# A graph-and-experts layer: rows scaled in place, statistics in three batches, fewer gathers ahead of the graph stage, self-loops scaled item by item, and whole-row routing

### What does this kernel compute?

```python
xn = layernorm(x)
# graph: h, logits, softmax over the edges of each destination, weighted sum
xg = layer_norm(xn, ln1_g, ln1_b)
h = (xg @ W).reshape(N, HEADS, HEAD_DIM)
a_src, a_dst = einsum(h, att_src), einsum(h, att_dst)
e = leaky_relu(a_src[src] + a_dst[dst], 0.2)      # src, dst with self-loops appended
ee = exp(e - segment_max(e, dst)[dst])
agg = segment_sum(h[src] * (ee / segment_sum(ee, dst)[dst])[:, :, None], dst)
out = layer_norm(agg + xg @ W_res + bias, ln2_g, ln2_b)
g = out + gelu(out @ ffn_w1 + ffn_b1) @ ffn_w2 + ffn_b2
x = x + g + mixer(xn)
# experts: top 2 of 8
t = layernorm(x)
probs = softmax(t @ Wr + br); top_p, top_idx = top_k(probs, 2)
y[e] = gelu((norm(t) * ln_g[e] + ln_b[e]) @ W1[e] + b1[e]) @ W2[e] + b2[e]
x = x + sum over the two chosen experts of weight * y
```

### What does the change do?

In setup the scaled rows are written into the place of `side` instead of a ring of four tiles; the statistics come in three batches (5, 10 and 10 tiles) instead of five; the first batch is scaled ahead of the weights' head sums; the last table store is cut in two; the work on the edges' items moves ahead of the maxima; and two groups of rows are gathered instead of four, the other two at the head of the graph stage. In the graph stage the scaling of the nodes' own rows, two large operations between items 1 and 2 before, becomes one block's operation in each of the first 25 items, behind its logits. In routing all 25 normalized tiles have places of their own, in the space of the weights of experts 4 and up; the tokens are stored in five pieces instead of 25; the split of the first weights is spread anew (ScalarE's high parts after tiles 3, 7, 11, 15 instead of 9, 13, 17, 21, VectorE's low parts 1 and 2 each one place earlier).

```diff
 CHUNKS = TILES // PER
-XS = 4
+EARLY = 2
...
-KEPT = 4
 CHUNK = 5
+XN_EXPERT = 4
...
+        batches = ((0, PER), (PER, 3 * PER), (3 * PER, TILES))
+        tables = ((0, 5), (5, 10), (10, 15), (15, 20), (20, 23), (23, TILES))
...
-            for c in range(CHUNKS):
-                lo, hi = chunk(c)
+            for lo, hi in tables:
                 sp.wait_ge(s_evac, hi)
                 sp.dma_start(k.table[lo * P:hi * P, :].rearrange("(t p) r -> p t r", p=P), k.agg[:, lo:hi, :]).then_inc(s_tab, 16)
-            sp.wait_ge(s_tab, 16 * CHUNKS)
+            sp.wait_ge(s_tab, 16 * len(tables))
...
-            pool.wait_ge(s_tab, 16 * CHUNKS)
-            for g in range(GRING):
+            pool.wait_ge(s_tab, 16 * len(tables))
+            for g in range(EARLY):
...
             def sums(c):
-                lo, hi = chunk(c)
-                dve.wait_ge(s_x[c], 16 if c < CHUNKS - 1 else 32)
+                lo, hi = batches[c]
                 for t in range(lo, hi):
+                    if t % PER == 0:
+                        dve.wait_ge(s_x[t // PER], 16 if t // PER < CHUNKS - 1 else 32)
                     m = nc.vector.bn_stats(stats[:, t, :], k.acc[:, t, :])
...
             def scaled(c):
-                lo, hi = chunk(c)
+                lo, hi = batches[c]
                 dve.wait_ge(s_root, c + 1)
                 link(nc.vector.reciprocal(st_a[:, lo:hi], root[:, lo:hi]))
                 link(nc.vector.tensor_tensor(st_a[:, lo:hi], st_a[:, lo:hi], var[:, lo:hi], ALU.mult))
                 link(nc.vector.tensor_tensor(st_a[:, lo:hi], st_a[:, lo:hi], root[:, lo:hi], ALU.add))
                 link(nc.vector.reciprocal(half[:, lo:hi], st_a[:, lo:hi]))
                 for t in range(lo, hi):
-                    after(dve, s_turned, t - XS + 1)
-                    nc.vector.tensor_scalar(xs[:, t % XS, :], k.acc[:, t, :], mean[:, t:t + 1], half[:, t:t + 1],
+                    nc.vector.tensor_scalar(k.side[:, t, :], k.acc[:, t, :], mean[:, t:t + 1], half[:, t:t + 1],
                                             ALU.subtract, ALU.mult).then_inc(s_xs, 1)
 
             sums(0)
+            scaled(0)
             dve.wait_ge(s_cols, 32)
-            link(nc.vector.tensor_scalar(g1c[:, 0, :], g1c[:, 0, :], 2.0, None, ALU.mult))
+            nc.vector.tensor_scalar(g1c[:, 0, :], g1c[:, 0, :], 2.0, None, ALU.mult).then_inc(s_doubled, 1)
             dve.wait_ge(s_prods, 2)
             for n in range(2):
                 m = nc.vector.tensor_reduce(w_h[:, :, D + n * GH:D + (n + 1) * GH],
                                             prod[:, n].rearrange("p k (h d) -> p k h d", h=GH), AX_X, ALU.add)
             m.then_inc(s_wa, 1)
-            scaled(0)
             sums(1)
             scaled(1)
+            dve.wait_ge(s_edge, 64)
+            nc.vector.tensor_copy(edge_f[:], edge_i[:]).then_inc(s_edge_f, 1)
             sums(2)
             scaled(2)
-            dve.wait_ge(s_edge, 64)
-            nc.vector.tensor_copy(edge_f[:], edge_i[:]).then_inc(s_edge_f, 1)
-            sums(3)
+
+            nc.vector.tensor_copy(root0[:, 1], sq[:])
+            nc.vector.tensor_scalar(root0[:, 0], sq[:], 1.0 / D, EPS, ALU.mult, ALU.add).then_inc(s_var, 1)
+            link(nc.vector.tensor_scalar(var[:], sq[:], 1.0 / D, EPS, ALU.mult, ALU.add))
             dve.wait_ge(s_edge_t, 1)
             nc.vector.tensor_copy(k.src_i[:], ps_e[0][:, 0:JG * GROUPS].rearrange("p (j g) -> p j g", j=JG))
             nc.vector.tensor_copy(k.dst_e[:], ps_e[1][:, 0:JG * GROUPS].rearrange("p (j g) -> p j g", j=JG)).then_inc(s_made, 1)
-            scaled(3)
-            sums(4)
-            scaled(4)
-
-            nc.vector.tensor_copy(root0[:, 1], sq[:])
-            nc.vector.tensor_scalar(root0[:, 0], sq[:], 1.0 / D, EPS, ALU.mult, ALU.add).then_inc(s_var, 1)
...
+
+            dve.wait_ge(s_evac, TILES)
+            by_head = k.agg[:, :, D:ROW].rearrange("p t h -> p h t")
+            link(nc.vector.tensor_reduce(gm[:, GH:2 * GH], by_head, AX_X, ALU.min))
+            nc.vector.tensor_reduce(gm[:, 0:GH], by_head, AX_X, ALU.max)
+            nc.vector.tensor_scalar(gm[:, GH:2 * GH], gm[:, GH:2 * GH], -1.0, None, ALU.mult).then_inc(s_made, 1)
+
...
             rooted(0)
-            rooted(1)
+            act.wait_ge(s_doubled, 1)
             for t in range(TILES):
-                if t % PER == 0 and t // PER + 2 < CHUNKS and t:
-                    rooted(t // PER + 1)
-                if t == (CHUNKS - 2) * PER:
-                    rooted(CHUNKS - 1)
+                if t == 4:
+                    rooted(1)
+                if t == 11:
+                    rooted(2)
+                if t == 17:
+                    act.wait_ge(s_var, len(batches) + 1)
+                    nc.scalar.activation(root0[:], root0[:], ACT.Sqrt).then_inc(s_root, 1)
                 gained(t)
                 if t:
                     kept(t - 1)
-            act.wait_ge(s_var, CHUNKS + 1)
-            nc.scalar.activation(root0[:], root0[:], ACT.Sqrt).then_inc(s_root, 1)
             kept(TILES - 1)
...
-                    m = nc.tensor.transpose(ps_t[t % 2][:, kt, :], xs[:, t % XS, kt * P:(kt + 1) * P], k.ident[:])
+                    m = nc.tensor.transpose(ps_t[t % 2][:, kt, :], k.side[:, t, kt * P:(kt + 1) * P], k.ident[:])
...
+                if t == TILES - 4:
+                    pe.wait_ge(s_made, made_starts)
+                    for n in reversed(range(FIELDS)):
+                        gap = FIELDS - 1 - n
+                        nc.tensor.matmul(ps_e[0][0:1, gap:WORDS], weight[0:TILES, n:n + 1], step_b[0:TILES, 0:WORDS - gap],
+                                         start=(gap == 0), stop=(n == 0))
+                    nc.tensor.matmul(ps_e[1][0:1, 0:GROUPS - GRING], start_g[:, 0:1], k.ident[:, 1:1 + GROUPS - GRING],
+                                     start=True, stop=True).then_inc(s_found, 1)
...
-            for g in range(GRING, GROUPS):
+            for g in range(EARLY, GROUPS):
                 slot = g % GRING
-                if slot == 0:
+                if slot == 0 and g >= GRING:
                     word = pool.value_load(k.need[0:1, g // GRING:g // GRING + 1], min_val=0,
                                            max_val=(1 << NEED_BITS * NEED_PER) - 1)
-                pool.wait_ge(s_wx, (word >> (NEED_BITS * slot)) & ((1 << NEED_BITS) - 1))
-                pool.sem_inc(k.s_passed, 1)
+                if g >= GRING:
+                    pool.wait_ge(s_wx, (word >> (NEED_BITS * slot)) & ((1 << NEED_BITS) - 1))
+                    pool.sem_inc(k.s_passed, 1)
                 for j in range(JG):
                     nc.gpsimd.indirect_dma_start(rows[:, slot, j, :], None, k.table, bass.IndirectOffsetOnAxis(
                         ap=k.src_i[:, j, g:g + 1], axis=0)).then_inc(s_row[slot], 16)
...
+            def self_loops(t):
+                if t == 0:
+                    dve.wait_ge(s_own_w, 1)
+                    link(nc.vector.tensor_copy(k.agg[:, :, D:ROW], own_w[:]))
+                hv = k.agg[:, t, 0:D].rearrange("p (h d) -> p h d", h=GH)
+                link(nc.vector.tensor_tensor(hv, hv, own_w[:, t, :].unsqueeze(2).to_broadcast([P, GH, GHD]), ALU.mult))
+
             def step(i):
                 logits(i)
+                if i < TILES:
+                    self_loops(i)
                 if i >= 1:
                     weigh(i - 1)
                 if i >= 2:
...
             nc.vector.tensor_copy(am[:, :, 2, :], am_rest[:]).then_inc(s_split, 1)
             select_t(0)
             select_t(1)
-            step(0)
-            step(1)
             link(nc.vector.tensor_tensor(own_z[:], k.node_am[:, :, 0:GH], k.agg[:, :, D:ROW], ALU.add))
             link(nc.vector.scalar_tensor_tensor(out=own_z[:], in0=own_z[:], scalar=SLOPE, in1=own_z[:], op0=ALU.mult,
                                                 op1=ALU.max))
             nc.vector.scalar_tensor_tensor(out=own_z[:], in0=own_z[:], scalar=k.cap[:, 0:1], in1=most, op0=ALU.subtract,
                                            op1=ALU.subtract).then_inc(s_own_z, 1)
-            dve.wait_ge(s_own_w, 1)
-            nc.vector.tensor_copy(k.agg[:, :, D:ROW], own_w[:])
-            for t0, t1 in ((0, 13), (13, TILES)):
-                hv = k.agg[:, t0:t1, 0:D].rearrange("p t (h d) -> p t h d", h=GH)
-                m = nc.vector.tensor_tensor(hv, hv, own_w[:, t0:t1, :].unsqueeze(3).to_broadcast([P, t1 - t0, GH, GHD]),
-                                            ALU.mult)
-            link(m)
-            for i in range(2, ITEMS):
+            for i in range(ITEMS):
                 step(i)
             weigh(ITEMS - 1)
...
             select(0)
             select(1)
+            act.wait_ge(s_own_z, 1)
+            nc.scalar.activation(own_w[:], own_z[:], ACT.Exp).then_inc(s_own_w, 1)
             for i in range(ITEMS):
-                if i == 2:
-                    act.wait_ge(s_own_z, 1)
```

(73 more changed lines are left out.)

### What does the profiler show before the change?

One profiled execution on the slowest core, in us unless ns is written; L12 is line 12 of the kernel. 1 busy time (PEld: TensorE's weight loads), 2 busy tenths in 40 slices (PEclk: granted clock), 3 DMA queues, 4 the chain that ended last, 5 costly groups with the idle time before them and its releaser, 6 DMA issues. The chain is left out here.

```text
span 1328.3 us, 30397 instructions
## 1 busy us (share of the span) xinstructions
PE 983.0 (74%) x8471; PEld 841.1 (63%) x8472; DVE 842.5 (63%) x1812; ACT 666.5 (50%) x1828; POOL 583.1 (44%) x595
## 2 busy tenths in 40 slices
PE   3804888888677758875699986220999999999950
PEld 2603777777565546554688976210899999999940
DVE  4436767767778757787888863893544444444425
ACT  2604776767567646563566643313544444444410
POOL 2043777777777767774700001415333333333210
PEclk9956999999889979997799995555999999999985
DMA  5333555555555656551000005516111111111127
GB/s 159 105 101 95 154 157 163 155 161 157 148 156 156 160 164 192 159 163 40 1 0 0 0 10 200 183 52 217 39 49 51 47 47 51 48 47 49 34 74 245
DMA packets 76930, 139.15 MB, mean 105 GB/s; under 512 B 14504, under 2 KB 44916, under 8 KB 76696
## 3 DMA queue, kind: packets, MB, share of 16 engines
q0 software_dynamic: 24960, 69.80, 19.3%
q1 hardware_dynamic: 45938, 62.31, 14.9%
q10 hardware_dynamic: 5926, 5.83, 1.3%
HBM read 119.31 MB, written 18.58 MB: 104 GB/s over the span
## 5 line engine op out<-in xcount | busy, mean ns | idle before, releaser
L641 POOL DMA_INDIRECT rows<-table,src_i x376 | 360.9, 960 | 154.1 <-issue 107.9
L954 PE MATMUL ps_sum<-wx,sel 128*128 128x264 f32 x976 | 267.1, 420 | 80.0 <-DVE wx L711 79.5
L954 PEld LDWEIGHTS ps_sum<-wx,sel 128*128 128x128 f32 x976 | 188.7, 203 | 126.6 <-DVE wx L711 96.5
L834 ACT ACTIVATE sel<-iota_n,dst_e 128x128 f32 x488 | 155.8, 392 | 192.8 <-PE ps_sum L954 160.7
L1129 ACT ACTIVATE e_hf<-e_ps_h,e_b 128x256 f32<-128x256 f32 x256 | 100.1, 473 | 170.3 <-PE e_ps_h L1081 170.3
L711 DVE TENSOR_TENSOR wx<-rows,ps_am 128x1024 f32<-128x1024 f32 x122 | 148.3, 1216 | 49.5 <-ACT ps_am L843 49.3
L1091 PE MATMUL e_ps_y<-w,e_hh 128*128 x1024 | 169.4, 273 | 0.0
L1081 PE MATMUL e_ps_h<-e_xh,w 128*128 128x256 bf16 x1024 | 160.1, 274 | 0.5 <-ACT e_hf L1129 0.5
L1736 POOL DMA_INDIRECT slots<-e_y,slot_i x64 | 63.5, 992 | 210.8 <-DVE e_y L1772 201.1
L1159 DVE TENSOR_TENSOR e_hl<-e_hf,e_hh 128x1024 bf16<-128x1024 f32 x64 | 78.4, 1226 | 114.5 <-ACT e_hh L1134 114.5
L1091 PE MATMUL e_ps_y<-w,e_hl 128*128 x512 | 139.6, 273 | 0.0
(11 more groups left out here) (342 smaller groups left out, 1898.4 us busy)
## 6 DMA issues: line engine op xcount, KB each, us to landing
dst_all<-dst_f SPq DMA_DIRECT2D x98, 256.0 KB
r_raw<-in_L_ffn_W_dram SPq DMA_DIRECT2D x16, 1024.0 KB, 7.5
rows<-table,src_i POOLq DMA_INDIRECT x392
table<-agg SPq DMA_DIRECT2D x5, 660.0 KB, 3.4
tokens<-r_scratch SPq DMA_DIRECT2D x25, 128.0 KB, 1.7
out_dram<-acc ACTq DMA_DIRECT2D x24, 128.0 KB
acc<-in_x_dram SPq DMA_DIRECT2D x4, 640.0 KB, 8.9
got<-slots SPq DMA_DIRECT2D x2, 1280.0 KB, 16.0
```

The lines of the kernel that those rows point to most:

```text
L641: nc.gpsimd.indirect_dma_start(rows[:, slot, j, :], None, k.table, bass.IndirectOffsetOnAxis(ap=k.src_i[:, j, g:g + 1], axis=0)).then_inc( ...
L834: m = nc.scalar.activation(sel[:, i % RING, j, :], k.iota_n[:, bass.ds(b * P, P)], ACT.Abs, scale=-1.0, bias=k.dst_e[:, j, bass.ds(g, 1)])
L954: m = nc.tensor.matmul(ps_sum[i % 2][:], sel[:, s, j, :], wx[:, s, j, :], start=(j == 0), stop=(j == JG - 1))
```

### How long did it take before?

| what | value |
|---|---|
| median of 3 runs | 1330.48 us |
| the profiled execution's own time | 1330.06 us |
| its span in the profile | 1328.3 us |
| busy: TensorE, VectorE, ScalarE, GpSimd | 983.0, 842.5, 666.5, 583.1 us |
| mean granted TensorE clock | 0.876 of full speed |
| gathers of edge rows in the graph stage (L641) | 376, 960 ns each |

### Did it help?

Change in run time: -2.8%.

| | before | after |
|---|---|---|
| median | 1331.12 us (4 runs, 1329.53 to 1333.04) | 1293.37 us (4 runs, 1291.01 to 1295.54) |
| ratio, 95% interval | | 0.9715 (0.9693 to 0.9738) |
| the profiled execution's own time | 1330.06 us | 1295.54 us |
| its span in the profile | 1328.3 us | 1293.7 us |
| TensorE, VectorE, ScalarE, GpSimd busy | 983.0, 842.5, 666.5, 583.1 us | 983.0, 837.9, 666.6, 582.6 us |

A forecast was written before the change was run, and what follows sets the result against it. The prediction took GpSimd's issue of row gathers, 1.27 us each, to bound the graph stage. From 1330.5 us it took 27.5 for setup and the graph stage's start and 10.5 for routing: 1292.5 us, range 1281 to 1305.

The forecast's parts named there:

- The main cause: Start of the graph stage: GpSimd, issuing 392 row gathers, waits 15.2 us for the first weighed item; this idle time goes.
- The restart of the gathers: Start of the graph stage: gathers as if begun at 66 instead of 96, 30 us, less 2 to 3: -27.5.
- small self-loop operations: Graph stage, first 25 items: the self-loop steps that now sit there take 2 to 3 us off the gain.
- time won before them is kept: Graph stage: GpSimd's 392 gathers set its end, so time won ahead of them lasts; -27.5 us carried whole.
- Setup: Stage before the first gather: the table is ready some 12 us sooner, near 59 instead of about 71.
- the ring's: Setup: rows scaled straight into their own place let VectorE run ahead; no separate size given.
- ScalarE's for variances: Setup: ScalarE waits 21.9 us for variances, 9.2 before the first tile and some 8 or 9 inside the tile loop.
- scaling the first batch early: Setup: the first scaling comes about 3 us earlier.
- Routing: Routing stage: -8.5 us from 25 tiles without the store wait, -2 from one low-part subtraction; term -10.5.
- Moving one low part of the expert weights off VectorE's chain: Routing: one low-part subtraction of 2.28 us leaves the chain ahead of the flags, -2 us.
- The weight pipeline behind it: Routing, behind the chain ahead of the flags: claimed unchanged.
- The strongest way to the other side: Ten-tile batches starve TensorE in setup and 25 self-loop steps make VectorE pace the items: 1336 us; slower was given 0.02.

### Why was the prediction right, and which of its terms were off?

The forecast was 1292.5 us, 1281 to 1305, and 1293.37 us was measured, a ratio of 0.9715 to before. The mechanism is the one forecast. That the two numbers lie within 1 us of each other is partly luck, in two ways: inside the forecast the gain of setup was put too high and the gain at the start of the graph stage too low by about as much; and the two profiled executions lie 34.5 us apart, 3.5 us less than the 38.0 that were forecast, while the medians lie 37.8 us apart.

**The main cause** is as forecast: GpSimd, which issues 392 row gathers at 1.25 us each, stood idle around the start of the graph stage, and the change takes that idle time away. Before, it waited 15.2 us for the first weighed item and 11.1 us for the second; after, 2.1 us and nothing. Together with a first gather that comes 8.8 us sooner, the 21st gather, the first behind the second weighed item, moved from 122.0 to 94.0 us. Undoing one part at a time showed what each is worth there. With four groups of rows gathered ahead again the 21st gather came 11.0 us later and the kernel took 1299.7 us. With the setup stage of before it came 9.3 us later and the kernel took 1298.7 us. With the self-loops scaled in two large operations again it came 5.0 us later and the kernel took 1297.8 us. At that gather these are 25.3 of the 28.0 us. In the kernel's time they don't add up so: against 1293.4 us the three cost 6.3, 5.3 and 4.4 us, 16.0 together, while the change as a whole brings some 27 us outside routing. Each delay by itself is in part made up later, as the next paragraph shows; no run undoes two of them together. Not restored by any of them is the wait of 3.7 us for the self-loops' exponentials between two items, and their logits of 1.2 us, which the change moves ahead of the first item.

**The restart of the gathers** was forecast as a gain of 30 us, less 2 to 3 for the small self-loop operations, so 27.5. 28.0 us were there at the 21st gather: 8.8 ahead of the first one, where 12 were forecast, and 19.2 behind it, where 15.5 were. The step that failed is "time won before them is kept": at the last gather 23.3 us were left, and routing began 23.5 us sooner, not 27.5. So the gathers do not run free of the items behind them. The lead was 27.3 us at gather 161, 23.0 at gather 241, and 23.3 at the last. The same showed in the variants: a delay of 11.0 us at the 21st gather (with four groups gathered ahead) was 5.0 at the last one, and one of 9.3 us (with the setup stage of before) was 4.1. In the four traces in which the 21st gather comes at 99 us or later (before among them) the remaining 371 gathers took 16.7 to 18.7 us beyond 1.2525 us each; in the four in which it comes at 94 us or sooner, 20.8 to 22.7 us. Nearly all of this difference lies in one place: from gather 161 to gather 241 the first four took 105.5 to 106.4 us and the other four 108.3 to 111.1. About 4 us are thus given back once, and not in proportion: moving the start from 94.0 to 85.5 cost nothing more. The size is a reading of single executions. A second execution of the same graph stage, in the kernel with the weight splits in their old places, had 24.7 us of lead left instead of 23.3.

What decides these 4 us was not isolated. In that stretch GpSimd waits 6.2 to 9.2 us for weighed items in the four traces that lose time there, against 4.6 to 6.3 in the others, and VectorE waits 9.4 to 11.2 us for SyncE's word that a group's destinations have landed, against 6.3 to 7.9; no run separates these from each other or shows what starts them. The granted TensorE clock there is 0.89 to 0.91 against 0.90 to 0.92, which doesn't tell them apart. With the self-loop products left out, 10.5 us of VectorE, the kernel took 1289.2 us, 4.2 us less; yet there too the lead fell from gather 161 to gather 241, from 28.6 to 25.0 us.

**Setup** was forecast to bring 12 us and brought 8.8. The waits named for it were the ring's and ScalarE's for variances. The ring's went, and of ScalarE's 21.9 us 10.4 are left, of which 7.0 are a wait of a new kind: the forecast missed that the change puts the conversion of the edge indices ahead of the third batch's statistics, where VectorE waits 6.95 us for the indices to arrive from memory. ScalarE then waits 7.0 us for the variances and TensorE 1.9 and 3.75 us, and the products of the next two tiles take 2.2 and 2.0 us instead of 1.2. With the conversion behind the third batch the first gather came at 53.7 us instead of 62.1 and the kernel took 1285.4 us. Without that wait, then, the new order of setup is worth 17 us, not 12. Which of its parts brings how much (rows in their own place, larger batches, the cut table store) was not tried. A smaller slip: scaling the first batch early was to gain 3 us and gained 2.1 (it starts at 11.78 instead of 13.89), since two small VectorE operations took 1.0 and 1.2 us instead of 0.17 beside GpSimd's products.

**The small self-loop operations** were to cost 2 to 3 us in the first 25 items. The lead didn't fall before gather 61 and was 1.1 us less at gather 81. Leaving the products out brought 2.8 us at the last gather and 4.2 us by the medians, so the cost is as forecast or somewhat above it, and most of it isn't paid in the first items.

**Routing** was forecast at -10.5 us and measured -10.5 (134.3 to 123.8 us). Its parts were nearly as given: the logits began 9.6 us sooner (8.5 forecast), for 25 tiles now run without the 12.65 us wait for token stores. Moving one low part of the expert weights off VectorE's chain from the logits to the rows' places was to bring 2 us, and the stretch from the logits to the fourth low part became 1.5 us shorter (52.0 to 50.5). The 2.3 us of that operation did leave it, but three holds of VectorE beside GpSimd, which both kernels have there on different operations, came to 11.5 us instead of 10.7. With the weight splits back in their old places and the whole rows kept, the kernel took 1294.5 us and the stretch from routing's first VectorE operation to the fourth low part 89.6 us, against 87.4 after and 98.5 before: four fifths are the whole rows' doing. The weight pipeline behind it was said to be unchanged, and the fourth low part to the first operation of the experts took 35.8 us before and 36.4 after.

**The strongest way to the other side** was that batches of ten tiles starve TensorE and that the small operations slow VectorE until it paces the items, 1336 us, a figure given without its working. Both happened in small part: TensorE did starve, but for want of the edge indices and not of statistics, and about 4 us of the gathers' 28 were lost again, for which VectorE's share is open.

### What carries over to other kernels?

Find the engine whose issue rate fills the long stage (here GpSimd, with 79 gathers in a stretch of 100 us, each 1.25 us behind the last), and count its idle time at the start of that stage: work that others must finish before it can go on belongs ahead of or spread behind the first items, and work of its own that the stage's start needn't wait for belongs inside the stage. Then ask, for each wait on memory that a reordering moves forward in an in-order engine, when the data land: a conversion that nobody needed yet held the statistics up for 7 us and hid 8.4 of the 17.2 us that setup had to give. Of a gain at the start of a stage that is nearly but not wholly bound by one engine, expect some to be given back; here it was 3.4 and 4.7 of 28 us in two executions. And read the executions' scatter before the sum: with the slowest of four runs in the trace, 3 us of the gain don't show in it.

### What did the runs show of the hardware?

A VectorE operation and GpSimd work can hold each other up, in both directions. In routing after the change, GpSimd's subtraction of 128x2048 values runs from 807.88 for 4.19 us, and a VectorE operation that takes 0.37 us in the kernel before stands in the trace for 4.10 us. The three fences are GpSimd after, VectorE after, and VectorE before:

```profile
807.88 4.19 POOL L1470 TENSOR_TENSOR w<-r_raw,w 128x2048 bf16<-128x2048 f32 x1 [8.86 <-ACT w L1490]
```

```profile
808.20 4.10 DVE L1598 SCALAR_TENSOR_TENSOR r_logit<-r_o,r_logit 128x200 f32<-128x200 f32 x1
```

```profile
841.40 0.37 DVE L1600 SCALAR_TENSOR_TENSOR r_logit<-r_o,r_logit 128x200 f32<-128x200 f32 x1
```

An operation with a single input, a conversion of 128x50 values that takes 0.19 us in the kernel before, stood for 4.07 us beside a later subtraction of GpSimd's, which began 0.03 us ahead of it:

```profile
826.84 4.05 POOL L1470 TENSOR_TENSOR w<-r_raw,w 128x2048 bf16<-128x2048 f32 x1 [4.07 <-ACT w L1490]
```

```profile
826.87 4.07 DVE L1625 CAST place_i<-place_f 128x50 int32<-128x50 f32 x1
```

The other way round, two gathers took 3.31 and 2.96 us instead of 0.95 beside the two large self-loop products. The Trainium skill, "GPSIMD Engine Reference", section "Specifications", names such a contention: GpSimd shares its memory interfaces with VectorE, and they collide where the VectorE operation has two inputs in the state buffer or runs in a two-port mode. The first operation held here has two such inputs, and so have the large products; the conversion has one, and in which mode it ran no trace shows. For transfers that GpSimd issues the Trainium skill, "SBUF — State Buffer", section "SBUF: two separate sides", says that GpSimd can't write their descriptors while VectorE runs an operation in a two-port mode. The 3.31 and 2.96 us are a hold of gathers too, but beside products with two inputs, and no run shows that these run in such a mode.

TensorE's clock fell in setup around the two waits of 1.9 and 3.75 us. The granted clock was 1.00 from 20 to 34 us, 0.72 from 34 to 38, 0.50 from 38 to 42 and 0.93 from 42 to 46; the same four products took 1.19 us before the waits, 2.18 and 2.02 us after them, then 1.08 again. With the conversion of the edge indices moved back, neither the waits nor the fall are there. So these stalls cost more than their own length. Not every one does: in the kernel before, TensorE waited 2.96 us in setup, the clock stayed at 1.00, and the products behind the wait took 1.18 us.
